# A four-layer transformer kernel with the order of its attention steps rewritten: x of odd steps normalised a step later, statistics ahead of roots, weights rounded in other steps, probabilities transposed and copied right behind the scores

## The chip, the cores and the metric

The program runs on the 8 cores of one Trainium2 chip. Each core works on 16 of the 128 sequences and nothing passes between cores. The time is the device time of the slowest core, in microseconds, and the median of the runs is quoted. Each core has a TensorE (PE, with its weight loads as PEld), a VectorE (DVE), a ScalarE (ACT), a GpSimd (POOL) and a SyncE (SP, which here issues all DMAs). Every engine works through its own list of instructions in order; an instruction whose semaphore isn't there yet holds up all that stand behind it on its engine.

## The reference

Each layer's result is added to x, 128 x 64 x 256 in float32. L0 and L3 are the same attention with different weights, L1 a cosine attention with a position bias from a small network, L2 a mixture of 8 experts with two shared chunks.

```python
# L0 and L3 (16 heads of 64, one key and value head, a null key in front)
xn = layernorm(x, g_in)
q = (xn @ Wq).reshape(b, n, H, DH).transpose(0, 2, 1, 3) * scale
k, v = split(xn @ Wkv)                        # null key and value put in front
sim = einsum('bhid,bjd->bhij', q, k) + bias   # causal and padding masks
out = einsum('bhij,bjd->bhid', softmax(sim), v).reshape(b, n, INNER) @ Wo
x = x + layernorm(out, g_out)
# L1: q = l2norm(q) * q_scale, k = l2norm(k) * k_scale, sim * 8, bias = MLP(position)
# L2: top 2 of 8 experts by a softmax router
y = sum_e weight[t, e] * (leaky(x @ w_gate[e]) * (x @ w_up[e])) @ w_down[e]
y = y + (leaky(x @ sw_gate) * (x @ sw_up)) @ sw_down
```

## The kernel before, in words

A core's 1024 tokens are 8 tiles of 128 tokens (two sequences of 64 each). The three attention layers make 24 attention steps, one for each tile and layer: steps 0 to 7 are L0, 8 to 15 are L1, 16 to 23 are L3. Between steps 15 and 16 stand the experts (L2), which run chunk by chunk and are not touched by the change, but for three constants in waits on weights.

Attention is a pipeline three steps deep. In step s, TensorE makes the values of step s-2 (`values`, L828, probabilities times v), the scores of step s (`scores`: the mask products L771 and 64 small products L786), the output projection of step s-2 (`out_projection`: L856 in three passes of 8 in L0 and L3, L847 in one pass in float32 in L1) and the transposes of the probabilities of step s-1 (`probs_transposed`, L806). Around these stand the "items": the work that makes q, k and v of a later pair of tiles m. An item is a tuple (kind, m, n, bank): xT transposes the normalised x, kv and q project it, kvt transposes keys and values, qs (L1 only) sums the squares of q per head and transposes the sums, kT transposes the normalised keys, pos and rows make L1's position bias. Items go through two PSUM banks, 0 (`pj_ps`) and 1 (the second half of `pt_ps`). The second half of the transposed probabilities goes through bank 1 too, so items of bank 1 and these transposes take turns. The table made by `schedule` gives each step three parts of items, and every engine runs through it in the same order: part 0, part 1, part 2.

The softmax of step s passes through four engines. VectorE adds the bias and takes the maximum (L1782, L1784; in L1 a product with the norms of q ahead, L1776), GpSimd subtracts it (`shift`, L1444), ScalarE takes the exponential (L1148), VectorE sums (L1789, L1792), GpSimd multiplies (`normalise`, L1452, its output is `pr`). Each of these runs twice, for two halves of the heads. TensorE transposes `pr` in the next step, ScalarE copies it (`take_probs`, L1156, out `prT`), and the step after that begins with `values`, whose result ScalarE takes (`take_out`, L1138, out `oT_high` or `oT_plain`); in L0 and L3 VectorE then makes `oT_low` (L1693). Then comes the output projection, its statistics on VectorE (`y_stats`, L1702 to L1708), the root on GpSimd (`norms`, L1417, L1418), a scaling on ScalarE (`scale_y`, L1144) and the sum into x (`finish_y`, L1438).

x of a coming tile is normalised five tiles ahead: in step s, VectorE takes the statistics of tile s+5 (`x_stats`, L1673, L1681), behind the root of the q norms (`query_norms`, L1717 to L1722, in odd steps of L1), GpSimd makes root and shift (L1418, L1426), and ScalarE ends the step with `normalised_x` (L1083), ahead of the next step's `take_out`. That holds for steps 0 to 10 and, two tiles at once in step 16, for 16 to 18. `prepare`, `round_gate`, `round_up`, `round_down` split weights into a high part (ScalarE) and a low part (VectorE or GpSimd, L1654, L1481).

"The scores' end" below is the end of step s's L786 products. A step is counted from the start of its `values`.

## Time and profile before

| what | us |
|---|---|
| median of 3 runs (468.04 to 468.17) | 468.09 |
| the profiled execution | 467.7 |
| its span on the slowest core, core 5 | 466.0 |
| spans of all cores | 458.9 to 466.0 |
| TensorE busy on core 5 | 387.2 (83%) |
| VectorE, ScalarE, GpSimd busy | 286.3, 215.4, 204.3 |
| DMA, mean rate | 35 GB/s |

The first part of the page shows busy time by engine, the second the span in 40 slices; there TensorE stands at nine tenths or more from slice 22 to 31, which are the experts (about 252 to 364 us), and at five to nine tenths in the attention steps. Its clock, in tenths of full speed, is at 9 or 7 there, that is at times on the lower of its two levels (1.2 and 2.4 GHz).

### The profile page before, as it was taken

The page shows a single profiled execution, that of the slowest core. Times are in us where ns is not written, and L with a number is a line of the kernel's source. Part 1 is how long each engine was busy: PE and PEld are TensorE (multiplying, and loading weights), DVE is VectorE, ACT ScalarE, POOL GpSimd, SP SyncE. Part 2 cuts the span into 40 slices and gives each one's busy share as a digit, 9 for nine tenths or more (in the row PEclk, how much of TensorE's full clock was granted, in tenths as well). Part 3 has the DMA queues.
Part 4 walks back from the last instruction along what each step waited for, and adds up shares of the span by engine and source line. Part 5 has one row for each costly group of instructions (what it writes and reads, how often), then busy time and mean ns, then how long its engine had stood idle before and what let it go on. Part 6 is the DMA issues. An engine that isn't in the chain of part 4 may idle for free.

```text
span 466.0 us, 10008 instructions; the slowest of 8 cores (458.9 to 466.0 us)
## 1 busy us (share of the span) xinstructions
PE 387.2 (83%) x3930; PEld 322.5 (69%) x3930; DVE 286.3 (61%) x629; ACT 215.4 (46%) x379; POOL 204.3 (44%) x289
## 2 busy tenths in 40 slices
PE   5778695988959759888698899999999787988773
PEld 5767584967739548676576577878789686877562
DVE  1465678667666683695977446747454435576772
ACT  3446456354654553646354425233534444555442
POOL 6673744455645533739676120003200333355752
PEclk9889899799997997999799999999999978999998
DMA  7774200002700200030002060000000000000000
GB/s 156 91 155 134 72 2 0 1 1 48 193 1 2 84 9 1 1 86 6 2 1 90 2 159 3 0 1 0 1 0 2 2 1 1 1 13 13 25 24 23
DMA packets 24966, 16.44 MB, mean 35 GB/s; under 512 B 11072, under 2 KB 24152, under 8 KB 24920
## 3 DMA queue, kind: packets, MB, share of 16 engines
q1 hardware_dynamic: 24920, 15.81, 14.2%
q8 instruction: 31, 0.51, 0.5%
q14 instruction: 15, 0.12, 0.1%
HBM read 14.75 MB, written 1.06 MB: 34 GB/s over the span
## 4 chain that ended last, share of the span: by engine, by line
PE 43%; issue 19%; DVE 14%; ACT 10%; POOL 10%; DMA 2%; SPq 1%; POOLq 0%; DVEq 0%; ACTq 0%
PE y_ps L856 8%; PE pj_ps L706 6%; PE y_ps L847 5%; PE sc_ps L927 4%; PE pt_ps L927 4%; PE pt_ps L706 3%; POOL ex L1444 3%; ACT oT_high L1138 2%; PE pv_ps L828 2%; DVE sc L1782 2%; DMA wo_landing<-in_L_cond_wg 2%; DVE den L1789 2%; POOL xy_rstd L1418 2%; PE pv_ps L958 2%; ACT prT L1156 2%
## 5 line engine op out<-in xcount | busy, mean ns | idle before, releaser
L1444 POOL TENSOR_TENSOR ex<-sc,mx 128x520 f32<-128x520 f32 x48 | 50.7, 1057 | 108.8 <-DVE mx L1784 106.5
L1452 POOL TENSOR_TENSOR pr<-ex,rc 128x512 f32<-128x512 f32 x48 | 50.2, 1046 | 39.8 <-DVE rc L1792 39.7
L1148 ACT ACTIVATE ex<-ex 128x520 f32<-128x520 f32 x48 | 30.5, 635 | 64.4 <-POOL ex L1444 64.4
L1789 DVE TENSOR_REDUCE den<-ex 128x8 f32<-128x520 f32 x48 | 33.3, 693 | 43.0 <-ACT ex L1148 42.8
L847 PE MATMUL y_ps<-wo_landing,oT_plain 128*128 128x256 f32 x128 | 35.5, 440 | 10.4 <-ACT oT_plain L1138 7.3
L847 PEld LDWEIGHTS y_ps<-wo_landing,oT_plain 128*128 128x128 f32 x128 | 27.8, 223 | 17.7 <-issue 8.4
L856 PE MATMUL y_ps<-wo_high,oT_high 128*128 128x256 f32 x120 | 20.7, 321 | 18.1 <-ACT oT_high L1138 15.1
L1784 DVE TENSOR_REDUCE mx<-sc 128x8 f32<-128x520 f32 x48 | 33.4, 695 | 1.6
L828 PE MATMUL pv_ps<-prT,vD 64*64 64x512 f32 x192 | 27.0, 634 | 7.5 <-ACT prT L1156 4.2
L856 PEld LDWEIGHTS y_ps<-wo_high,oT_high 128*128 128x128 f32 x120 | 17.4, 216 | 22.5 <-ACT oT_high L1138 18.5
L1156 ACT ACTIVATE prT<-pt_ps 128x512 f32<-128x512 f32 x48 | 26.0, 591 | 9.4 <-PE pt_ps L806 9.3
L1782 DVE TENSOR_TENSOR sc<-sc_ps,bias_late 128x512 f32<-128x512 f32 x32 | 22.0, 687 | 13.1 <-PE sc_ps L786 12.4
L806 PE MATMUL pt_ps<-ident,pr 128*128 128x128 f32 x192 | 26.0, 273 | 2.8 <-ACT kvT L1100 2.8
L806 PEld LDWEIGHTS pt_ps<-ident,pr 128*128 128x128 f32 x192 | 21.6, 140 | 4.4 <-issue 4.0
L1230 ACT ACTIVATE hid_high<-qT_odd 128x512 fp32r<-128x512 f32 x20 | 12.6, 629 | 25.4 <-PE y_ps L958 22.7
L1486 POOL TENSOR_TENSOR wo_low<-wo_landing,wo_high 128x1024 fp32r<-128x1024 f32 x2 | 4.8, 2404 | 43.4 <-ACT wo_high L1060 43.4
L1878 DVE TENSOR_TENSOR qT_odd<-qT_odd,pt_ps 128x512 f32<-128x512 f32 x20 | 13.7, 686 | 14.2 <-PE pt_ps L927 14.1
L1891 DVE TENSOR_TENSOR hid_low<-qT_odd,hid_high 128x512 fp32r<-128x512 f32 x20 | 13.8, 688 | 12.4 <-ACT hid_high L1230 12.4
L1438 POOL TENSOR_TENSOR X<-X,yc 128x256 f32<-128x256 f32 x24 | 17.6, 731 | 6.6 <-ACT yc L1144 6.6
L1693 DVE SCALAR_TENSOR_TENSOR oT_low<-pv_ps,vectors_early,oT_high 128x512 fp32r<-128x512 f32 x16 | 11.3, 746 | 12.8 <-ACT oT_high L1138 12.8
L856 PE MATMUL y_ps<-wo_low,oT_high 128*128 128x256 f32 x120 | 18.9, 306 | 0.0
L1083 ACT ACTIVATE xn<-X,xy_shift,xy_rstd 128x256 f32<-128x256 f32 x13 | 7.8, 599 | 23.5 <-POOL xy_shift L1426 23.5
(374 smaller groups left out, 1158.1 us busy)
## 6 DMA issues: line engine op xcount, KB each, us to landing
wq_landing<-in_L_cond_Wq SPq DMA_DIRECT2D x3, 1024.0 KB, 6.8
X<-in_x SPq DMA_DIRECT2D x4, 256.0 KB, 6.2
wo_first<-in_L_cond_Wo SPq DMA_DIRECT2D x1, 1024.0 KB, 8.4
wo_landing<-in_L_cond_Wout SPq DMA_DIRECT2D x1, 1024.0 KB, 8.3
wq_landing<-in_L_cond_w_gate SPq DMA_DIRECT2D x2, 512.0 KB, 10.3
w_down_landing<-in_L_cond_w_down SPq DMA_DIRECT2D x1, 1024.0 KB, 5.8
wq_landing<-in_L_cond_w_up SPq DMA_DIRECT2D x2, 512.0 KB, 4.9
wo_landing<-in_L_cond_Wo SPq DMA_DIRECT2D x1, 1024.0 KB, 7.4
```

Of the source, the lines that this page charges most:

```text
L706: last = nc.tensor.matmul(dst, w[:, k, cols], x[:, k, :], start=(i == 0), stop=(i == len(steps) - 1))
L806: last = nc.tensor.transpose(prT_ps[:, n, :], pr[:, s % 2, n].rearrange("p k j -> p (k j)"), ident[:, :])
L828: last = nc.tensor.matmul(pv_ps[c * DH:(c + 1) * DH, b, :], vD[row, m % 3, t * SEQ + b, :], prT[row, :, b * S:(b + 1) * S], start=True, st ...
L847: last = nc.tensor.matmul(y_bank(s), oT_plain[:, n, :], wo_raw["L1"][:, n, :], start=(n == 0), stop=(n == NP - 1))
L856: last = nc.tensor.matmul(y_bank(s), outs[:, n, :], weights[:, n, :], start=(part == n == 0), stop=(part == 2 and n == NP - 1))
L927: last = nc.tensor.matmul(bank, lhsT, rhs, start=(n == 0), stop=(n == len(steps) - 1))
L1156: nc.scalar.activation(prT[:, part, :], prT_ps[:, part, :], ACT.Copy).then_inc(prT_ready, 1)
L1444: tt(ex[:, k], sc[:, k], mx[:, k].unsqueeze(2).to_broadcast([P, NP, S + 1]), ALU.subtract).then_inc(shifted, 1)
L1452: tt(pr[:, s % 2, :, k, :], ex[:, k, :, 0:S], rc[:, k].unsqueeze(2).to_broadcast([P, NP, S]), ALU.mult).then_inc(pr_ready, 1)
L1782: tt(sc[:, k, :, 0:S], sc_ps[:, k], W[layer(s)]["bias"][:, k], ALU.add).then_inc(scores_used, 1)
L1784: nc.vector.tensor_reduce(mx[:, k], sc[:, k], AX_X, ALU.max).then_inc(max_ready, 1)
L1789: linked(nc.vector.tensor_reduce(den[:, k], ex[:, k], AX_X, ALU.add))
```

## The change

No computation is added or taken away. What changes is the order, on all five engines.

1. TensorE transposes the probabilities of step s-1 right behind the scores of step s (before: behind the output projection and the items of part 1). ScalarE copies them right behind `take_out`. The waits on banks follow.
2. In even steps the item (q, m, 1) moves from part 1 to part 0, ahead of the output projection.
3. ScalarE normalises the x of an odd step in the step behind it, ahead of its exponentials. That of even steps stays at the end.
4. VectorE takes the statistics of y and x ahead of the root of the q norms.
5. The four `pos` items go to steps 2, 3, 5 (part 1) and 5 (before: 1, 2, 4, 5), and their vector work with them.
6. Weights: ScalarE's rounding stands ahead of the exponentials instead of at the end; the gate weights are rounded in steps 6 and 7 (before: 8 and 9, their low part 10 and 11), the up weights in 13 and 14 (before: 14 and 15). GpSimd's low parts come in eight pieces of half the size, two in each of steps 12 to 15, one ahead of `normalise`. SP loads the gate weights ahead of the position bias, and the up weights ahead of the down weights.

```diff
 def even_step(m):
-    return [[], [("q", m, 1, 0)], [("q", m, 2, 0), ("q", m, 3, 1)]]
+    return [[("q", m, 1, 0)], [], [("q", m, 2, 0), ("q", m, 3, 1)]]
...
-    for at, entry in ((1, ("pos", 0, 0, 0)), (2, ("pos", 1, 0, 0)), (4, ("pos", 2, 0, 0)), (5, ("pos", 3, 0, 0))):
-        plan[at][2].append(entry)
+    for at, n in ((2, 0), (3, 1), (5, 3)):
+        plan[at][2].append(("pos", n, 0, 0))
+    plan[5][1].insert(0, ("pos", 2, 0, 0))
...
@@ sync
+            sp.wait_ge(prep_ready, 2)
+            for k in range(KC):
+                sp.dma_start(w_gate[:, k], ...).then_inc(w_gate_landed, 16)
             bank, count = freed("pos", 3)
             sp.wait_ge(item_free[bank], count)
             sp.dma_start(rel_dram, rel_sb).then_inc(rel_stored, 16)
...
@@ tensor
-                elif at not in (PRO, END) and bank and due(at - 1, at) and (kind, m, n, bank) in PARTS[at][2]:
+                elif at not in (PRO, END) and bank and due(at - 1, at):
                     pe.wait_ge(prT_ready, 2 * at)
...
                 scores(s)
+                if due(s - 1, s):
+                    probs_transposed(s - 1)
                 items(s, 0)
                 if due(s - 2, s):
                     out_projection(s - 2)
                 items(s, 1)
-                if due(s - 1, s):
-                    probs_transposed(s - 1)
                 items(s, 2)
...
@@ scalar
                 if due(s - 2, s):
                     take_out(s - 2)
+                if due(s - 1, s):
+                    take_probs(s - 1)
                 items(s, 0)
                 if due(s - 3, s):
                     scale_y(s - 3)
+                if s % 2 == 0 and s and alone(s - 1):
+                    normalised_x(x_tile_at(s - 1)[0], s - 1)
+                if s == 2:
+                    for k in range(KC):
+                        prepare("L1", "kv", k)
+                if s in (3, 4):
+                    prepare("L1", "q", s - 3)
+                if s in (6, 7):
+                    round_gate(s - 6)
+                if s in (11, 12):
+                    round_down(s - 11)
+                if s in (13, 14):
+                    round_up(s - 13)
+                if s in (1, 4):
+                    pos_exponential(s // 4)
                 exponential(s, 0)
                 items(s, 1)
-                late = s % 2 and not cosine(s)
-                if not late:
-                    exponential(s, 1)
-                if due(s - 1, s):
-                    take_probs(s - 1)
-                if late:
-                    exponential(s, 1)
-                if s in (1, 3):
-                    pos_exponential(s // 2)
+                exponential(s, 1)
                 items(s, 2)
-                for tile in x_tile_at(s):
-                    normalised_x(tile, s)
+                if s % 2 == 0 or not alone(s):
+                    for tile in x_tile_at(s):
+                        normalised_x(tile, s)
...
@@ gpsimd
+            def weights_low(s, n):
+                if s in (12, 13):
+                    down_low(2 * (s - 12) + n)
+                if s in (14, 15):
+                    up_low(2 * (s - 14) + n)
...
                 if due(s - 3, s):
                     finish_y(s - 3)
+                weights_low(s, 0)
                 for k in range(2):
                     normalise(s, k)
...
+                weights_low(s, 1)
...
@@ vector
                 for k in range(2):
                     sums(s, k)
-                for kind, m, n, bank in ITEMS[s]:
-                    if (kind, n) == ("qs", 1):
-                        query_norms(m)
                 if due(s - 2, s):
                     y_stats(s - 2)
                 if x_tile_at(s):
                     x_stats(x_tile_at(s), s)
+                for kind, m, n, bank in ITEMS[s]:
+                    if (kind, n) == ("qs", 1):
+                        query_norms(m)
...
-                if s in (10, 11):
-                    gate_low(s - 10)
+                if s in (6, 7):
+                    gate_low(s - 6)
```

Two places in the order of the instructions. First TensorE in step 7, from the mask products of the scores to the last product of kv (the 64 products of the scores stand between the first two rows and are left out here). Before:

```order
L771 MATMUL sc_ps<-maskb,sequence 64x512 x4
...
L748 MATMUL pt_ps<-bias_late,reverse 128x512
L680 MATMUL pj_ps<-ident,xn 128x128 x4
L723 MATMUL pt_ps<-sq,pair_ones 32x512 x4
L856 MATMUL y_ps<-wo_high,oT_high 128x256 x8
L856 MATMUL y_ps<-wo_low,oT_high 128x256 x8
L856 MATMUL y_ps<-wo_high,oT_low 128x256 x8
L729 MATMUL pj_ps<-ident,sums_sb 128x128 x4
L706 MATMUL pt_ps<-xT_even_high,wkv_inner_high 128x256 x2
...
L806 MATMUL pt_ps<-ident,pr 128x128 x8
```

After, the same stretch (lines are three lower in the changed file: L803 is `probs_transposed`, L853 the output projection, L720 the sums of squares):

```order
L768 MATMUL sc_ps<-maskb,sequence 64x512 x4
...
L803 MATMUL pt_ps<-ident,pr 128x128 x8
L745 MATMUL pt_ps<-bias_late,reverse 128x512
L677 MATMUL pj_ps<-ident,xn 128x128 x4
L720 MATMUL pt_ps<-sq,pair_ones 32x512 x4
L853 MATMUL y_ps<-wo_high,oT_high 128x256 x8
```

The transposes moved ahead of two items and the output projection. The items with `pt_ps` are in bank 1, which the transposes fill just before.

Second ScalarE from the last items of step 9 to the exponentials of step 10. Before (L1083 is `normalised_x`, L1048 `round_gate`, L1138 `take_out` of step 8, L1156 `take_probs` of step 9):

```order
L1108 ACTIVATE kU<-pj_ps 128x256
L1083 ACTIVATE xn<-X,xy_shift,xy_rstd 128x256
L1048 ACTIVATE wq_outer_high<-wq_landing 128x1024
L1138 ACTIVATE oT_plain<-pv_ps,vectors_late 128x8x64 x2
L1144 ACTIVATE yc<-yc,xy_rstd 128x256
L1148 ACTIVATE ex<-ex 128x520
L1114 ACTIVATE qT_even<-pj_ps 128x512
L1117 ACTIVATE sq<-qT_even 128x512
L1148 ACTIVATE ex<-ex 128x520
L1156 ACTIVATE prT<-pt_ps 128x512 x2
```

After (L1135 is `take_out`, L1153 `take_probs`, L1111 a copy of q, L1141 `scale_y`, L1080 `normalised_x`):

```order
L1105 ACTIVATE kU<-pj_ps 128x256
L1135 ACTIVATE oT_plain<-pv_ps,vectors_late 128x8x64 x2
L1153 ACTIVATE prT<-pt_ps 128x512 x2
L1111 ACTIVATE qT_even<-pj_ps 128x512
L1114 ACTIVATE sq<-qT_even 128x512
L1141 ACTIVATE yc<-yc,xy_rstd 128x256
L1080 ACTIVATE xn<-X,xy_shift,xy_rstd 128x256
L1145 ACTIVATE ex<-ex 128x520 x2
```

`take_out` now stands first in the step, and the odd step's `normalised_x` ahead of the exponentials.

## Rows read from the trace of the kernel before

**Rows 1.** Windows view, stretches of steps: length, busy by engine (instructions), clock, DMA.

```profile
36.80:118.80 82.00, 65.35 (x831) 56.35 (x830) 58.84 (x121) 43.16 (x76) 40.96 (x50) 0.94 0.12 33
118.80:151.30 32.50, 26.49 (x297) 21.74 (x296) 21.16 (x53) 16.62 (x30) 17.63 (x28) 0.89 0.22 65
151.30:186.30 35.00, 25.80 (x286) 20.82 (x285) 21.39 (x54) 17.20 (x30) 14.71 (x22) 0.90 0.10 31
186.30:213.50 27.20, 23.41 (x277) 18.85 (x276) 21.03 (x49) 15.89 (x28) 15.59 (x22) 1.00 0.15 40
213.50:237.10 23.60, 19.21 (x223) 14.60 (x222) 17.33 (x42) 11.36 (x20) 18.57 (x22) 0.86 0.01 2
237.10:364.00 126.90, 123.14 (x759) 98.64 (x758) 73.03 (x152) 50.70 (x90) 23.91 (x28) 1.00 0.09 24
364.00:466.00 102.00, 77.95 (x1047) 67.36 (x1046) 58.28 (x117) 45.58 (x81) 48.08 (x64) 0.93 0.04 12
```

**Rows 2.** Waits of TensorE: total us, times, longest us.

```profile
PE y_ps L856 <- ACT oT_high L1138: 15.1, 12, 4.5
PE y_ps L847 <- ACT oT_plain L1138: 7.3, 5, 5.1
PE pj_ps L734 <- DVE wo_landing L1609: 4.4, 1, 4.4
PE y_ps L847 <- DVE yc L1708: 3.1, 1, 3.1
PE y_ps L856 <- issue: 2.9, 1, 2.9
```

**Rows 3.** Timeline of ScalarE, step 10: start, us, instruction [idle before, releaser].

```profile
170.99 0.60 ACT L1083 ACTIVATE xn<-X,xy_shift,xy_rstd 128x256 f32<-128x256 f32 x1 [4.03 <-POOL xy_shift L1426]
171.49 1.04 ACT L1048 ACTIVATE wq_outer_high<-wq_landing 128x1024 fp32r<-128x1024 f32 x1
172.44 1.24 ACT L1138 ACTIVATE oT_plain<-pv_ps,vectors_late 128x512 f32<-128x512 f32 x2
```

**Rows 4.** Windows of L856 (length, PE, PEld, clock, DMA): steps 4, 6 and 18.

```profile
81.00:87.00 6.00, 5.49 (x24) 5.19 (x24) 0.50 0.01 3
109.60:112.90 3.30, 3.13 (x24) 2.93 (x24) 1.00 0.31 70
391.60:396.20 4.60, 4.43 (x24) 4.26 (x24) 0.66 0.02 4
```

**Rows 5.** Windows of L847, the same columns: steps 10, 11 and 14.

```profile
173.70:180.50 6.80, 6.59 (x16) 5.03 (x16) 0.56 0.01 2
190.80:194.60 3.80, 3.72 (x16) 2.96 (x16) 1.00 0.00 0
228.00:235.00 7.00, 6.66 (x16) 5.07 (x16) 0.55 0.01 2
```

**Rows 6.** Groups by line, 151.3 to 186.1: busy us, mean ns, idle before.

```profile
L1444 POOL TENSOR_TENSOR ex<-sc,mx 128x520 f32<-128x520 f32 x4 | 4.2, 1055 | 7.2 <-DVE mx L1784 7.2
...
L1789 DVE TENSOR_REDUCE den<-ex 128x8 f32<-128x520 f32 x4 | 2.8, 692 | 8.1 <-ACT ex L1148 8.1
...
L1148 ACT ACTIVATE ex<-ex 128x520 f32<-128x520 f32 x4 | 2.5, 630 | 3.0 <-POOL ex L1444 3.0
...
L1156 ACT ACTIVATE prT<-pt_ps 128x512 f32<-128x512 f32 x4 | 2.1, 588 | 0.0
...
L723 PE MATMUL pt_ps<-sq,pair_ones 128*32 128x512 f32 x8 | 1.1, 605 | 0.0
```

**Rows 7.** Timeline of VectorE, steps 21 and 22: `oT_low`.

```profile
425.52 1.41 DVE L1693 SCALAR_TENSOR_TENSOR oT_low<-pv_ps,vectors_late,oT_high 128x512 fp32r<-128x512 f32 x2 [2.68 <-ACT oT_high L1138]
...
433.48 1.40 DVE L1693 SCALAR_TENSOR_TENSOR oT_low<-pv_ps,vectors_late,oT_high 128x512 fp32r<-128x512 f32 x2
```

**Rows 8.** Timeline of VectorE, step 9: two instructions of the root.

```profile
164.99 0.92 DVE L1720 TENSOR_TENSOR root_a<-root_b 128x32 f32<-128x32 f32 x1
...
166.39 0.19 DVE L1720 TENSOR_TENSOR root_a<-root_b 128x32 f32<-128x32 f32 x1
```

More of the change, by code:

```diff
@@ L127, in items_until @@
     return sum(len(ITEMS[slot]) for slot in SLOTS[:SLOTS.index(at)])
-def items_until_transposes(at):
-    return items_until(at) + sum(len(part) for part in PARTS[at][:2])
 def freed(kind, m, n=0):
@@ L620, in _ @@
                              ).then_inc(w_up_landed, 16)
-            sp.wait_ge(up_split, KC)
+            sp.wait_ge(y_done, NT)
+            sp.dma_start(w_down, a["L2_cond_w_down"].rearrange("e m n -> m e n")).then_inc(w_down_landed, 16)
+            sp.wait_ge(up_split, 2 * KC)
             load_q_weights("L3")
@@ L1477, in keys, with down_low, up_low @@
                    w["nk"].unsqueeze(1).unsqueeze(1).to_broadcast([P, 2, 2, DH]), ALU.subtract).then_inc(kd_ready, 1)
-            def round_low(n, parts, whole, rounded, done):
-                pool.wait_ge(rounded, n + 1)
-                tt(parts[1], whole, parts[0].bitcast(F32), ALU.subtract).then_inc(done, 1)
+            def down_low(n):
+                part = slice(n * E // 4, (n + 1) * E // 4)
+                pool.wait_ge(down_rounded, n // 2 + 1)
+                tt(down_parts[1][:, part], w_down[:, part], down_parts[0][:, part].bitcast(F32), ALU.subtract).then_inc(down_split, 1)
+            def up_low(n):
+                k, part = n // 2, slice(n % 2 * E // 2, (n % 2 + 1) * E // 2)
+                pool.wait_ge(up_rounded, k + 1)
+                tt(up_parts[1][:, k, part], w_up[:, k, part], up_parts[0][:, k, part].bitcast(F32), ALU.subtract).then_inc(up_split, 1)
+            def weights_low(s, n):
[3 more added lines that the diff above has]
+                    up_low(2 * (s - 14) + n)
             def out_low(name, half):
@@ L1514, in step @@
                         keys(m)
-                if s in (12, 13):
-                    half = slice((s - 12) * E // 2, (s - 11) * E // 2)
-                    round_low(s - 12, [part[:, half] for part in down_parts], w_down[:, half], down_rounded, down_split)
-                if s in (14, 15):
-                    round_low(s - 14, [part[:, s - 14] for part in up_parts], w_up[:, s - 14], up_rounded, up_split)
+                weights_low(s, 1)
             first_constants()
@@ L1816, in step @@
                     pos_start(0)
-                if s in (2, 3, 4):
-                    prepare("L1", ("kv", "q", "q")[s - 2], (0, 0, 1)[s - 2])
                 if s == 2:
-                    prepare("L1", "kv", 1)
+                    for k in range(KC):
+                        prepare("L1", "kv", k)
+                if s in (3, 4):
+                    prepare("L1", "q", s - 3)
                 if s in (4, 5):
                     null_key(s - 4)
-                if s in (10, 11):
-                    gate_low(s - 10)
+                if s in (6, 7):
+                    gate_low(s - 6)
                 if s == MOE_TILES - 2:
```

39 lines of the change are left out of this document (12 added, 27 removed).

## The prediction

> **What bounds the kernel now.** I read the windows by stretches of steps first, then TensorE's waits, then timelines around the longest of them. In the windows [rows 1] the reader is to see that the experts (237.1 to 364.0 us) are full: TensorE is busy for 123.14 of 126.9 us, so nothing in this change can shorten them. The attention stretches are not: 65.35 of 82.0 us (steps 1 to 6), 26.49 of 32.5 (steps 7, 8), 25.80 of 35.0 (9, 10), 23.41 of 27.2 (11, 12), 19.21 of 23.6 (13, 14), 77.95 of 102.0 in L3. VectorE, the third column, is never fuller than TensorE, so no engine is the bound there: each step is a chain through four engines.
>
> The waits [rows 2] name what TensorE lacks. The out projection waits for `oT_high` (15.1 us, 12 times) and for `oT_plain` (7.3 us, 5 times), once more for 2.9 us with the releaser not seen, once 4.4 us for VectorE's copy of the position network, and once 3.1 us for `yc`. ScalarE's timeline of step 10 [rows 3] shows the first cause: `normalised_x` stands idle for 4.03 us on GpSimd's shift, then takes 0.60 us, the rounding of the q weights behind it 1.04 us, and only then does `take_out` (1.24 us) start, though the values were long there. Every even step of L0 and L1 begins so, because x of the odd step is last in VectorE's and GpSimd's list.
>
> The windows of the out projection show a second price. In step 6, at clock 1.00, its 24 products of L856 take 3.13 us; in step 4, after a wait, the clock is 0.50 and they take 5.49; in step 18 it is 0.66 and 4.43 us [rows 4]. For L847 it is 3.72 us at 1.00 (step 11), 6.59 at 0.56 (step 10), 6.66 at 0.55 (step 14) [rows 5]. So a stop ahead of the out projection is paid for twice: TensorE runs the lower level, 1.2 GHz, behind it.
>
> **What goes.** The 18 waits for `oT` sum to 15.1 + 7.3 + 2.9 = 25.3 us; short ones of 0.3 us remain as hand-over, 18 x 0.3 = 5.4, so 20 can go. The slow products give back 5.49 - 3.13 = 2.36 (steps 4 and, alike by my estimate, 8: 4.7), 2.87 in step 10, 2.94 in step 14, 1.30 in step 18: 11.8. The position wait is 4.4, `yc` 3.1 (in the changed order y's statistics no longer stand behind the root of the q norms). Total 39 us. It is an upper figure: it supposes that nothing is late next.
>
> **What takes its place, stretch by stretch.** I followed the changed order on all five engines with the durations of the old trace, starting each instruction at the later of its engine and its inputs.
>
> Steps 1 to 6. In steps 4 and 6 `take_out` starts with the values; about 4.7 us of waiting and slow products go per such step, and the 4.4 of the position network too. Against it stand the position's exponential ahead of the softmax in step 1 (TensorE then waits 2.6 us for a later `kvT`), the item pos 2 behind `xT_low` in step 5 (3.1) and a later x (1.8). Net +7 us.
>
> The pairs of L1. What is late next is the chain of q norms, since the items of bank 1 (the sums of squares, and `rows`) now wait for `take_probs`: y and x statistics, GpSimd's root and shift, x 0.60, `take_out` 1.24, two copies of 0.588 [rows 6], squares 1.1, the out projection 3.72, transposed sums, the root, three VectorE passes of 0.69 for each half (L1789 has the same tile as the maxima), the shift 1.06, the exponential 0.63, the sum 0.69. With the smaller copies and sums between them my following gives 28 to 29 us for a pair, whichever it is. Before, the pairs took 32.5, 35.0 and 27.2: +4, +6, -1. Steps 13 and 14 hold no x of a next pair; there the transposes ahead of the out projection wait for `pr`, and `front(0, 0)` waits for the last x: 24.6 against 23.6, -1.
>
> Experts: 0. Gate and up weights are loaded and split earlier than now, and 126.9 us is TensorE's own work. The gate load moved ahead of the position bias on SP's queue: it has no waiter before the experts, and the bias behind it lands, by my following, with 4 us to spare; without that cover the step that needs the bias is late by the difference, which I bound between 0 and 8 us.
>
> L3. Only parts 1 and 3 act. Step 18 loses its wait of 2.9 and its 1.30 of slow products, about 4 together; step 19 gets 1.2. The last steps are then VectorE's: `oT_low` starts 7.96 us apart in steps 21 and 22, waiting 2.68 us for ScalarE in the first [rows 7]; `oT_low` 1.41, four passes at 0.69, 0.5 of waiting, two sums at 0.9 and y statistics 1.2 make 7.7, and I put 8.1 with the hand-overs. Together +6.5.
>
> Edits costed at nothing: the weights' rounding (1.04 each) ahead of the exponentials in steps 6, 7 and 11 to 14, and GpSimd's pieces (1.2 by the size of its other operations) ahead of `normalise`. They are hidden because TensorE meets `pr` of step s-1 only behind the scores of step s; in the old trace `pr(9)` is ready some 1.5 us before the mask products of step 10, and the scores come on top. If that cover were gone each would cost its 1.04 to 1.2 us, 14 pieces, about 15 us. A piece below nothing is excluded: they moved no work off an engine.
>
> Sum: 7 + 4 + 6 - 1 - 1 + 0 + 6.5 = 21.5. Hand-following misses the semaphore hand-overs, 0.05 to 0.1 us at some 15 places per pair or twice that per stretch, and I keep one stretch at the lower clock: -3.5. Gain 18 us. Against the profiled execution of 467.7 us (span 466.0) that is 449.7; the median of the runs is 468.09, so 450.1. I take 450.0.
>
> **The rivals.** A: everything named goes and nothing takes its place, 468 - 39 = 429. For it: the waits are large and single. Against it: in all stretches but L3 the chain through the q norms is nearly as long as the pair. If half of what I put in its place is hidden, 438 is the end.
>
> B: the odd steps give it back. For it: the sum over both halves waits 8.1 us for `ex` in 35 us, GpSimd's shift 7.2 us for `mx`, the exponential 3.0 for the shift [rows 6]; these engines are chained so tightly that an `ex` pushed back by two copies and x is late by as much. Against it: in steps 10 to 14 the old order had the same work ahead of it, only as a wait. Half the gain: 458 to 459.
>
> D: the change does not do what it says; the stop moves from the out projection to the transposes and to x. For it: the same amount of serial work stands in each pair. Against it: the 4.03 us of idle ScalarE [rows 3] is not work. 467.
>
> C, slower. Transposes are now between scores and out projection. Ahead of the first exponential ScalarE has two copies (1.18), x (0.60) and a rounding (1.04), 2.8 us more than before, while `pr` of the step was ready only about 1.5 us ahead of the scores. Where `pr(s-1)` ends behind the scores' end of step s, TensorE stops in front of the transposes and drops to the lower level: 1.3 us of wait and 0.7 of slow products, 2 us in each of 22 steps, 44 against 39 saved: 473. It decides from the point where the pushed-back softmax is not done within the next step's values and scores. Against it: the copies stand there in half of the steps already by the time `ex` is wanted, since GpSimd's shift ends later than they do.
>
> E: contention on VectorE. The same root operation of 128x32 takes 0.92 us once and 0.19 us a little later in step 9 [rows 8]. With the statistics ahead of the roots, GpSimd's norms run beside root operations, as do its pieces of the weights, and the low part of the gate weights beside the softmax of steps 6 and 7. Some 0.7 us on each of 7 chains of the L1 pairs' roots is 5 us: 455. The Trainium skill has such a rule (SBUF — State Buffer, "SBUF: two separate sides"): a VectorE operation with two inputs in SBUF and a GpSimd operation hold one pair of ports exclusively, and the loser blocks for the whole instruction. The pair of rows agrees with it, as 0.73 us more is less than one operation of GpSimd of about a microsecond.
>
> **How the numbers follow.** Forecast 450, chance 0.53, by itself 444 to 456. A .10, B .17, E .10, C .06, D .04. All but C and D, 0.90, are faster by over 0.2%; 0.2%, 0.9 us, is about what a measurement of this kernel can tell from no change. D is the same, 0.04; C slower, 0.06. For the range, the low end 438 takes half of A in; the high end 461 takes in B and E and part of the 8 us of a late bias; out stay the rest of A, D and C, about 0.2.
>
> **What the profile after would show.** Right, step by step: waits of the out projection for `oT` near 0.3 us each, all windows of its 24 products near 3.13 us; no idle time before x in even steps; the L1 pairs 28 to 29 us; transposes of steps 9 to 14 without waits for `pr` beyond 1 us; sums of squares waiting for `prT`; experts at 126.9; `oT_low` in L3 some 8.1 us apart. Wrong: the transposes waiting for `normalise` in more than a few steps (C), the clock below 0.9 in the L1 stretches, roots of over 0.4 us on the mean (E), the position bias landing late, or pairs of over 31 us (B).

## The result, and the profile after

The changed kernel took 460.13 us (median of 4 runs, 458.75 to 461.39) against 468.13: a ratio of 0.984, interval 0.981 to 0.986. It is faster, clear of the noise, and inside the range of 438 to 461, but by 8 us (under 2%) where 18 were forecast. The ratios here and below take in only runs in which both dies of the chip kept pace, so a kernel whose dies are both slowed by the clock still counts. The profiled execution took 460.57, its span 458.6 (before 467.7 and 466.0). The view of all cores tells more than the median:

```profile
core 0: 457.3 us, clock 0.901
core 1: 457.2 us, clock 0.903
core 2: 440.1 us, clock 0.965
core 3: 440.6 us, clock 0.957
core 4: 440.0 us, clock 0.965
core 5: 441.2 us, clock 0.961
core 6: 458.6 us, clock 0.898
core 7: 456.7 us, clock 0.903
```

Four cores end 17 us ahead of the other four, with the same program. The reader is to see the second column: the late cores were granted 0.90 of the clock, the early ones 0.96, as all cores of the kernel before (0.945 to 0.963). The windows of core 6, by stretches that answer to [rows 1] (counted from the mask products; then two windows of 15 us), show where:

```profile
33.20:105.70 72.50, 62.77 (x835) 54.24 (x838) 59.29 (x120) 44.88 (x79) 41.77 (x50) 0.98 0.18 50
105.70:137.20 31.50, 26.74 (x300) 20.33 (x296) 21.98 (x50) 15.17 (x27) 15.80 (x25) 0.89 0.25 70
137.20:171.60 34.40, 27.35 (x288) 22.13 (x284) 23.22 (x61) 18.34 (x33) 19.25 (x30) 0.84 0.11 32
171.60:199.70 28.10, 26.97 (x280) 21.66 (x276) 18.44 (x47) 17.14 (x30) 14.69 (x19) 0.81 0.00 1
199.70:226.20 26.50, 20.99 (x230) 14.80 (x225) 18.57 (x43) 12.25 (x21) 18.23 (x23) 0.77 0.01 2
226.20:363.30 137.10, 134.71 (x750) 108.70 (x742) 70.50 (x150) 49.01 (x87) 22.97 (x30) 0.86 0.09 22
363.30:458.60 95.30, 76.34 (x1047) 66.83 (x1046) 58.11 (x117) 46.12 (x81) 48.12 (x64) 0.95 0.04 13
...
315.00:330.00 15.00, 15.00 (x73) 11.82 (x72) 8.64 (x22) 7.67 (x14) 6.46 (x6) 0.81 0.00 0
330.00:345.00 15.00, 15.00 (x85) 12.01 (x84) 6.82 (x11) 4.19 (x8) 0.00 (x0) 0.99 0.01 1
```

and the same stretches of core 3, an early one:

```profile
33.30:106.10 72.80, 63.92 (x836) 56.10 (x838) 59.55 (x120) 44.81 (x79) 41.40 (x49) 0.95 0.17 45
106.10:136.50 30.40, 25.65 (x300) 19.83 (x296) 21.95 (x50) 15.17 (x27) 15.78 (x25) 0.94 0.25 72
136.50:170.50 34.00, 26.95 (x288) 21.94 (x284) 23.18 (x61) 18.16 (x33) 18.98 (x29) 0.85 0.10 32
170.50:195.60 25.10, 23.06 (x284) 18.84 (x280) 18.43 (x47) 17.01 (x30) 13.56 (x18) 1.00 0.01 1
195.60:220.70 25.10, 18.17 (x226) 13.09 (x222) 18.59 (x43) 12.41 (x21) 19.68 (x26) 0.89 0.01 2
220.70:345.90 125.20, 122.66 (x754) 98.77 (x746) 70.93 (x150) 48.55 (x87) 23.26 (x30) 0.99 0.09 24
345.90:440.60 94.70, 75.40 (x1047) 65.92 (x1046) 57.97 (x117) 46.16 (x81) 48.11 (x64) 0.96 0.04 13
```

On core 6 the clock stands at 0.81, a third value beside the two levels that the prediction knew, from 169 to 330 us (on cores 0, 1, 6 and 7 it begins within 0.3 us of the same time from the start; TensorE drops to 0.50 once in between, from 223 to 226 us on core 6). It falls over steps 11 to 15 and most of the experts, and ends inside them, with TensorE busy for 15.00 us of 15 on both sides of the end. Step 15 and the experts take 137.1 us there and 125.2 on core 3.

The change itself did what it says. TensorE's waits on core 3 (us in total, times, longest), against [rows 2]:

```profile
PE pt_ps L803 <- POOL pr L1448: 6.7, 6, 1.9
PE pj_ps L886 <- POOL X L1434: 5.0, 1, 5.0
...
PE pt_ps L803 <- DVE ksb L1746: 3.4, 2, 2.0
...
PE pt_ps L745 <- issue: 3.3, 1, 3.3
...
PE pj_ps L677 <- ACT xn L1080: 2.8, 2, 1.5
PE y_ps L853 <- DVE yc L1713: 2.7, 1, 2.7
PE pt_ps L720 <- issue: 2.6, 3, 1.5
...
PE pj_ps L853 <- ACT oT_high L1135: 1.4, 1, 1.4
...
PE pj_ps L731 <- DVE xT_even_low L1735: 0.9, 1, 0.9
...
PE y_ps L844 <- ACT oT_plain L1135: 0.8, 1, 0.8
...
PE y_ps L853 <- ACT oT_high L1135: 0.4, 1, 0.4
```

Ahead of the out projection TensorE waits 1.4 + 0.8 + 0.4 = 2.6 us for `oT`. The 1.4 (into `pj_ps`, the last projection of all) stood there before as well and is not in the 25.3 us of [rows 2], so these 25.3 are 1.2 now. New are waits at the transposes (L803: 6.7 for `pr`, half of it in L3, and 3.4 behind VectorE's copies of the keys), at `rows` in step 7 (L745, 3.3), at `xT` (L677), at the squares (L720) and for `yc` near the end of L3 (L853, 2.7).

### The profile page after: what moved, and what is told of

It reads as the page before. It is cut to its first block, busy times and chain, and to the rows that moved or that the text cites. A ratio compares the mean times of both kernels' runs of the same rounds, so it can differ in the third digit from the quotient of the medians.

```text
span 458.6 us, 10019 instructions; the slowest of 8 cores (440.0 to 458.6 us)
## 1 busy us (share of the span) xinstructions
PE 399.2 (87%) x3930; PEld 329.8 (72%) x3930; DVE 285.6 (62%) x629; ACT 217.7 (47%) x379; POOL 204.0 (44%) x293
## 4 chain that ended last, share of the span: by engine, by line
PE 35%; issue 19%; POOL 11%; DVE 4%; ACT 2%; POOLq 0%; DVEq 0%; ACTq 0%
PE y_ps L844 7%; PE sc_ps L924 5%; PE pt_ps L924 4%; POOL ex L1440 4%; POOL pr L1448 3%; PE pj_ps L703 2%; PE pv_ps L955 2%; PE y_ps L853 2%; PE pv_ps L825 2%; PE y_ps L955 2%; PE pt_ps L703 2%; PE pt_ps L803 1%; PE sc_ps L783 1%; POOL xy_rstd L1414 1%; POOL wo_low L1494 1%
## 5 line engine op out<-in xcount | busy, mean ns | idle before, releaser
L1794 DVE TENSOR_REDUCE den<-ex 128x8 f32<-128x520 f32 x48 | 33.2, 691 | 23.8 <-ACT ex L1145 23.5
L1153 ACT ACTIVATE prT<-pt_ps 128x512 f32<-128x512 f32 x48 | 26.5, 597 | 25.7 <-PE pt_ps L803 25.7
L803 PE MATMUL pt_ps<-ident,pr 128*128 128x128 f32 x192 | 27.6, 286 | 10.0 <-POOL pr L1448 6.1
L803 PEld LDWEIGHTS pt_ps<-ident,pr 128*128 128x128 f32 x192 | 21.4, 144 | 12.6 <-issue 9.1
L825 PE MATMUL pv_ps<-prT,vD 64*64 64x512 f32 x192 | 28.7, 671 | 1.4 <-ACT prT L1153 1.4
L853 PEld LDWEIGHTS y_ps<-wo_high,oT_high 128*128 128x128 f32 x120 | 17.2, 212 | 7.8 <-ACT oT_high L1135 4.4
L853 PE MATMUL y_ps<-wo_high,oT_high 128*128 128x256 f32 x120 | 19.7, 312 | 3.2 <-DVE yc L1713 2.7
L703 PE MATMUL pj_ps<-xT_even_high,wq_outer_high 128*128 128x256 f32 x76 | 16.6, 302 | 3.8 <-ACT kvT L1097 3.2
L853 PE MATMUL y_ps<-wo_low,oT_high 128*128 128x256 f32 x120 | 18.1, 297 | 0.0
L853 PE MATMUL y_ps<-wo_high,oT_low 128*128 128x256 f32 x120 | 17.3, 288 | 0.7 <-DVE oT_low L1698 0.7
## 6 DMA issues: line engine op xcount, KB each, us to landing
wo_first<-in_L_cond_Wo SPq DMA_DIRECT2D x1, 1024.0 KB, 10.3
```

The lines of the kernel that those rows point to most:

```text
L703: last = nc.tensor.matmul(dst, w[:, k, cols], x[:, k, :], start=(i == 0), stop=(i == len(steps) - 1))
L803: last = nc.tensor.transpose(prT_ps[:, n, :], pr[:, s % 2, n].rearrange("p k j -> p (k j)"), ident[:, :])
L825: last = nc.tensor.matmul(pv_ps[c * DH:(c + 1) * DH, b, :], vD[row, m % 3, t * SEQ + b, :], prT[row, :, b * S:(b + 1) * S], start=True, st ...
L853: last = nc.tensor.matmul(y_bank(s), outs[:, n, :], weights[:, n, :], start=(part == n == 0), stop=(part == 2 and n == NP - 1))
L1153: nc.scalar.activation(prT[:, part, :], prT_ps[:, part, :], ACT.Copy).then_inc(prT_ready, 1)
L1794: linked(nc.vector.tensor_reduce(den[:, k], ex[:, k], AX_X, ALU.add))
```

## The experiments

Two questions: where the attention's gain came from and went, and what the stretches at 0.81 are. Of the second, theory L says that the denser order brings them, theory U that the moved load of the up weights does, theory H that the chip or the moment does; later a theory T was added (the transposes behind the scores in L1). "Long" below is a stretch at 0.81 of some 160 us on a pair of cores, read from each core's mean clock (0.91 or less against 0.93 to 0.98), or from the trace where there is one. Each ratio is to the kernel before on the same chip; where the record has none, times stand alone.

**First four kernels (one chip).** (The result above is from a chip that isn't known.) In the changed kernel, ScalarE's x of step 9 at the end of its step again:

```diff
-                if s % 2 == 0 and s and alone(s - 1):
+                if s % 2 == 0 and s and alone(s - 1) and s != 10:
...
-                if s % 2 == 0 or not alone(s):
+                if s % 2 == 0 or s == 9 or not alone(s):
```

> The changed kernel with one edit: ScalarE's normalised_x of step 9 stands at the end of step 9 again, ahead of take_out of step 10. Theory L (load): on cores 0, 1, 6 and 7 the clock went to 0.81 at 169 us because no stop of TensorE was left ahead of it. With a stop of some 4 us back at the start of step 10, followed by a stretch at 0.50, no core shows 0.81, and the time is what the free cores show (span 441, with around 2 us outside it: 443) plus 4 of stop and 3 of slow products: about 450. Rival U (the up weights' load, now at 150 to 160 us beside steps 8 and 9, brings it): 0.81 stays on several cores, time 462 to 465. Rival H (chance of the chip, no cause in the order): 0.81 on some cores or not, and on the kernel before as often.

Measured 445.83, ratio 0.956 (0.953 to 0.959), no long stretch, spans 439.5 to 443.3 in the profiled execution. That looked like theory L, but the stop that should have come back did not: the spans are those of the early cores of the changed kernel (440.0 to 441.2). So the run could not tell the theories apart; it shows that x of step 9 has room on either side in the changed order, and, as nearly as any run here, what the change is worth without 0.81: 20.3 us (the changed kernel itself had a long stretch in each of its 15 runs).

SyncE's load of the up weights held back (theory U):

```diff
             sp.wait_ge(gate_split, KC)
+            sp.wait_ge(scores_used, 2 * 12)
             for k in range(KC):
                 sp.dma_start(w_up[:, k], ...
```

> The changed kernel with SyncE's load of the up weights held back to the end of the scores of step 11 (about 190 us instead of 150). Theory L: 0.81 stays on several cores from about 169 us, time 459 to 462 as the changed kernel. Rival U: no core at 0.81, time about 443 (the rounding of these weights stands in step 13, the load has 10 us of room).

Measured 454.34, ratio 0.975 (0.971 to 0.978), and 9 us more than the one above. The edit brought a stop of its own, which ScalarE's timeline shows:

```profile
187.77 1.06 ACT L1063 ACTIVATE down_high<-w_down_landing 128x1024 fp32r<-128x1024 f32 x1 [10.29 <-DMA w_down_landing<-in_L_cond_w_down]
```

The down weights stand behind the up weights on SyncE's queue, and step 11 rounds them ahead of its exponentials. As a test of U it is void, as no kernel had a long stretch here; U falls further down, where kernels that don't move this load (the kernel before, and parts 1 to 3 alone) have them. It prices that new place of the rounding: one late load there stops all engines, 10.3 us of wait for 9 of time.

Part 1 alone, and part 3 alone, on the kernel before:

> The kernel before with part 1 alone: transposes behind the scores, copies behind take_out. The stops of even steps stay (x of odd steps still ahead of take_out), but TensorE does 1.1 us of transposes in each before it stops. Theory L: stops remain, no core at 0.81; time 460 to 465. If the transposes now wait for normalise in many steps: 470 or more.

Measured 456.18, ratio 0.978 (0.975 to 0.981), 4 us below the 460 to 465 expected.

> The kernel before with part 3 alone: x of an odd step normalised in the next step ahead of its exponentials. The waits for oT in even steps go (about 18 us) with their slow products (about 9). If nothing takes their place 441; with the q norms' chain late next, 452 to 456. Theory L: where the stops at 157 to 177 us are gone, cores with 0.81 appear, and the time is 460 to 465 instead. Rivals U and H: none at 0.81.

Measured 453.20, ratio 0.973 (0.968 to 0.978), within the 452 to 456. Neither, nor any of the seven runs of the kernel before, had a long stretch on that chip.

**Next four (another chip).**

> The changed kernel itself, word for word, on one chip with its variant that keeps x of step 9 at the end of the step. Theory L (the order of the changed kernel brings the 0.81): cores at 0.81 for some 160 us again, 459 to 461, 14 us above the variant. Theory H (the chip or the moment brings it, not this order): no long stretch at 0.81, all spans near 441, 444 to 446 as the variant.

Measured 459.87 (449.73 to 462.30), long stretches in 4 of 4 runs. The run at 449.73 has a trace: only cores 4 and 5 were at 0.81, from 54 to 212 us, that is over attention, and ended at 444.4 and 447.8 us, where the other cores ended at 439.9 to 445.5.

> The changed kernel with x of step 9 at the end of step 9, once more, beside the changed kernel. Theory L: 445 to 447 with no long stretch at 0.81. Theory H: the same as the changed kernel within 1 us, whichever state both are in; if the chip brings it, this one has long stretches at 0.81 too and 459 to 461.

Measured 458.85 (444.78 to 460.97), long stretches in 3 of 4 runs: the kernel that had none on the last chip. The kernel before had them in 3 of 7 here, at 477 to 478 instead of 465 to 466. So they are not brought by the change alone, and the attempt above hadn't removed them. H holds so far as that.

> The kernel before with part 4 alone: statistics of y and x ahead of the root of the q norms. By the forecast the 3.1 us wait for yc in step 14 goes, and x of steps 9 and 11 comes 2.4 to 3 us earlier, which shortens the stop ahead of the out projection in steps 8, 10 by as much: 6 to 9 us faster, 458 to 460 where before has 466. If it only moves the wait to the roots (scores' product with qr late): within 1 us of before.

Measured 459.40, ratio 0.985 (0.980 to 0.991), as expected; one run of four had a long stretch, at 468.65. Its windows of steps 7 and 8 and of 9 and 10 (29 us each at clock 1.00, against 32.5 and 35.0):

```profile
116.60:145.50 28.90, 24.49 (x300) 19.29 (x296) 20.81 (x53) 16.67 (x31) 17.76 (x28) 1.00 0.17 46
145.50:174.60 29.10, 22.90 (x291) 18.77 (x287) 21.76 (x54) 17.24 (x31) 14.79 (x21) 1.00 0.11 38
```

> The kernel before with parts 1, 2 and 3 (transposes and copies behind the scores, the q item ahead of the out projection, x of odd steps a step later), without the moved statistics, position items and weights. Alone part 1 brought 10 us and part 3 brought 13 on the last chip. If they are independent 23: 443. If both take the same stops away, some 17: 449. Theory L: where stops of steps 8 to 10 are gone, long stretches at 0.81 may come and put 12 on it: 460.

Measured 457.29 (454.39 to 461.17), long stretches in 6 of 6 runs, on one to two pairs. Its six early cores span 437.7 to 441.2: parts 1 to 3 bring all that the whole change brings (440.0 to 441.2).

**Next four (the first chip again): where do steps 9 and 10 lose?** Part 3 alone runs them in 27.4 us, parts 1 to 3 in 33.0. The windows of steps 7 and 8, then 9 and 10, of part 3 alone:

```profile
115.10:147.90 32.80, 26.76 (x300) 20.74 (x296) 21.16 (x53) 17.60 (x32) 19.40 (x33) 0.91 0.20 58
147.90:175.30 27.40, 23.45 (x291) 19.09 (x287) 22.32 (x54) 16.49 (x30) 13.12 (x16) 0.98 0.14 40
```

and of parts 1 to 3:

```profile
107.20:135.10 27.90, 23.96 (x304) 19.25 (x300) 18.94 (x47) 14.13 (x26) 14.46 (x24) 1.00 0.33 81
135.10:168.10 33.00, 24.67 (x292) 19.69 (x288) 23.99 (x63) 19.98 (x35) 17.97 (x25) 0.90 0.10 33
```

Theory K put this on bank 1 (the transposes behind the scores wait for VectorE's copies of keys and values, and the squares for the copied probabilities). The test left the transposes late in steps 9 to 15, and with them ScalarE's copies and the item (q, m, 1), which the cut below leaves out:

```diff
+def early(s):
+    return s < 9 or s >= MOE_TILES
...
-                if due(s - 1, s):
+                if due(s - 1, s) and early(s):
                     probs_transposed(s - 1)
```

> The kernel before with parts 1 to 3, but with transposes and copies left behind the second items in steps 9 to 15, and the q item with them. Theory K (the wait of odd L1 steps comes from bank 1: transposes behind the scores wait for VectorE's copies of keys and values, the squares for the copied probabilities): steps 9 and 10 take 27.8 us as with part 3 alone (33.1 with parts 1 to 3), 11 and 12 take 27.2 (27.6), 13 and 14 22.5 (24.1); spans of the cores at full clock 432 to 434 against 439.5, time 436 to 439. Rival: the gains of part 3 alone in steps 9 and 10 came from the longer stop ahead of them; then 439 again. If cores stand at 0.81 for some 160 us over the experts, these are 12 to 15 us longer and set the time.

Measured 444.01, ratio 0.953 (0.950 to 0.956), spans 440.0 to 442.8, where K had 436 to 439 and 432 to 434. Steps 9 and 10 take 33.2 us in its trace, not 27.8. Theory K falls, its rival stands (part 3 alone had its gain there from the longer stop ahead of it). TensorE in step 9 of this kernel, behind the scores (L686 is `xT`):

```profile
142.86 1.09 PE L686 MATMUL pj_ps<-ident,xn 128*128 128x128 f32 x4 [4.72 <-ACT xn L1091]
```

and ScalarE, which ends step 8 with that x:

```profile
142.12 0.60 ACT L1091 ACTIVATE xn<-X,xy_shift,xy_rstd 128x256 f32<-128x256 f32 x1 [1.76 <-POOL xy_shift L1439]
```

The changed kernel, core 3, at the same place:

```profile
139.72 1.06 PE L803 MATMUL pt_ps<-ident,pr 128*128 128x128 f32 x8 [1.89 <-POOL pr L1448]
142.28 0.63 PE L677 MATMUL pj_ps<-ident,xn 128*128 128x128 f32 x4 [1.50 <-ACT xn L1080]
144.36 1.93 PE L720 MATMUL pt_ps<-sq,pair_ones 128*32 128x512 f32 x8 [1.45 <-issue]
```

Take the transposes away and the three waits (4.84 us) become one of 4.72, for x of step 8. A shorter step 8 gives nothing back in step 9, since the end of step 8 on VectorE, GpSimd and ScalarE is what both wait for: the four steps 7 to 10 take 60.2 us with part 3 alone and 60.9 with parts 1 to 3. (With part 4 alone, which brings the statistics of x forward, they take 58.0: the two windows above.)

> The changed kernel with a stop of TensorE put in behind the scores of steps 8, 10 and 12, until VectorE has taken these scores (2.5 to 3 us each, and slow products behind it). Theory L (load): stretches at 0.81 come less often than in the kernels of the same call without stops (in the last call 3 of 44 pairs of cores against 20 of 56); spans at full clock 441 + 3 x 3 to 4 = 450 to 454, time 455. Theory H (chip alone): as often as in the others, and then 465 to 470.

The edit, behind the scores:

```diff
                 scores(s)
+                if s in (8, 10, 12):
+                    pe.wait_ge(scores_used, 2 * s + 2)
```

Measured 461.26, ratio 0.990 (0.988 to 0.993), 15 us above the 445.83 of the changed order without 0.81. The stops came out far longer than the 2.5 to 3 us expected, as VectorE was further behind than I had taken it:

```profile
PE pt_ps L803 <- DVE sc L1789: 21.9, 3, 9.2
```

Of 21.9 us of stops 15 reach the end. That is more than the 455 expected. None of these four kernels had a long stretch, so L and H stayed open.

> The kernel before with parts 1 to 4. Part 4 alone took 3 us off steps 7, 8 and 5 us off steps 9, 10 (stretches 31.9 to 28.9 and 34.8 to 29.4), and put 2 on 13, 14. If its gain is still to be had beside parts 1 to 3: spans 433 to 436 at full clock; if the chain through bank 1 sets these steps, as theory K says: within 1 us of 439.5.

Measured 445.76, ratio 0.956 (0.954 to 0.959), spans 440.7 to 444.2, where 433 to 436 were expected if part 4 still gained: nothing gained, or 1 to 2 us lost. Part 4 gains 7 us alone and none beside parts 1 to 3.

> The changed kernel, all of its six parts, but transposes and copies behind the second items in steps 9 to 15. Theory K: steps 9 and 10 go from 32.5 to 28 us, 13 and 14 from 25.2 to 23; spans at full clock 433 to 435 against 441. Rival (the weights' rounding ahead of the exponentials is what holds these steps): 438 to 441.

Measured 440.69, ratio 0.947 (0.944 to 0.951), spans 434.8 to 439.0. Steps 9 to 14 take 80.2 us (31.5, 24.8, 23.9) against 84.2 on core 3 of the changed kernel, 4 us less, in smaller pieces than theory K had it. It is 25 us faster than the kernel before.

**Three more (that chip, later): does the order bring the 0.81?**

> The changed kernel, once more, on one chip with the two below. Theory L and a chip that shows 0.81: in most runs at least one pair of cores has it, 457 to 461 us, while the kernel before has it in fewer runs. Theory H on such a chip: the kernel before has it in as large a share of its runs (then 476 to 478). On a chip without it both theories say 444 to 446.

> The changed kernel with the transposes of steps 9 to 15 left late, once more. Without long stretches at 0.81 in either: 440 to 443, some 4 us below the changed kernel. With them 453 to 457, and by theory L as often as the changed kernel, being as dense.

> The changed kernel with three stops of TensorE put in (behind the scores of steps 8, 10 and 12), once more: 461 without 0.81. Theory L on a chip that shows it: fewer pairs of cores with long stretches than the changed kernel. Theory H: as many, and then 472 or more.

The changed kernel: 459.42 (458.99 to 462.85), ratio 0.990 (0.986 to 0.994), long stretches in 7 of 7 runs. The variant with late transposes: 441.48, ratio 0.945 (0.942 to 0.947) in the runs without, long stretches in 2 of 6. One of these two, at 466.58, had two cores with a mean clock of 0.827 over 464.6 us and two with 0.881 and 0.887; it has no trace, but means as low as that need more than one stretch of 160 us. With stops: in 3 of 6, at 476, against 459 to 462 without. The kernel before: in 5 of 11, at 477 to 479, against 466 to 467. The densest kernel had them no oftener than the least dense, so L falls in the form that density alone brings them. Not in the form of the first expectation (no stop of TensorE left ahead): the variant with late transposes keeps a stop of 4.5 us in step 9, where the changed kernel has none over 1.9. Theory T was made up to fit.

**The last three (a third chip).**

> The kernel before with parts 1 to 3, once more, beside the same with late transposes in steps 9 to 15. If this chip and moment show long stretches at 0.81 at all: theory T and theory L both expect them in nearly every run (6 of 6 before), 454 to 461 us. If not, 443 to 445.

> The kernel before with parts 1 to 3 and late transposes in steps 9 to 15, once more (same density: 441 against 439.5 at full clock). Theory T: long stretches at 0.81 in a third to a half of the runs, as in the kernel before. Theory L: as often as in parts 1 to 3 with early transposes, in nearly every run.

> The changed kernel with late transposes in steps 9 to 15, a third time. Theory T: in at most half of the runs a long stretch at 0.81, median 441. Theory L: being the densest, in nearly every run, median 455.

Here all had them: parts 1 to 3 in 6 of 6 (456.30), with late transposes in 5 of 5 (448.96, ratio 0.960, 0.957 to 0.963), the variant of the changed kernel in 7 of 7 (457.94, ratio 0.979, 0.974 to 0.983), and the kernel before in 10 of 11, at 465.5 to 470.6. (These last two ratios hold 0.81 on both sides. The first one, 0.984, holds it in every run of the changed kernel, and on the other side in none of the cores that were profiled.) So this chip can't tell T from L: T had the orders with late transposes in half of their runs, as the kernel before, and the kernel before itself stood at 10 of 11. What falls is that early transposes are needed. What these traces give is the price. The variant of the changed kernel, core 0, whose clock is at 0.81 from 224 to 384 us, in step 15 with the experts:

```profile
217.00:358.70 141.70, 138.38 (x750) 111.92 (x743) 70.52 (x150) 48.76 (x87) 22.91 (x30) 0.82 0.08 21
```

Core 3 of the same execution, step 15 with the experts:

```profile
216.40:342.40 126.00, 122.31 (x754) 98.36 (x746) 70.33 (x150) 48.41 (x87) 23.14 (x30) 1.00 0.09 24
```

The kernel with parts 1 to 3 and late transposes, core 0, at 0.81 from 59 to 217 us, that is over attention alone; steps 1 to 6, and step 15 with the experts:

```profile
33.90:112.50 78.60, 69.61 (x836) 59.95 (x838) 59.87 (x121) 44.87 (x78) 42.19 (x52) 0.83 0.12 33
...
226.00:351.90 125.90, 122.15 (x750) 98.25 (x742) 72.26 (x151) 49.90 (x89) 24.11 (x29) 1.00 0.10 24
```

and steps 1 to 6 of that kernel without 0.81, on the chip before (its step 15 with the experts takes 125.9 us too):

```profile
34.10:109.00 74.90, 64.95 (x835) 56.44 (x838) 59.77 (x120) 44.57 (x78) 40.63 (x49) 0.93 0.10 27
```

Two stretches of one length: over attention it costs 446.5 - 440.1 = 6.4 us of span, since there TensorE has idle time to run into. The other costs 454.7 - 435.3 = 19.4, of which 141.7 - 126.0 = 15.7 lie in step 15 and the experts, where TensorE has hardly any. Even there the price is not the whole of the clock: by my estimate from these windows, the 119 us of that work that fell into the stretch took 134, 13% more, with the clock 19% lower.

## Why the prediction was wrong

The forecast by its own terms, against core 3 (full clock) and core 6 (0.81), both minus the kernel before:

| term | forecast | core 3 | core 6 |
|---|---|---|---|
| steps 1 to 6 | +7 | +10.1 | +10.4 |
| 7 and 8 | +4 | +2.1 | +1.0 |
| 9 and 10 | +6 | +1.0 | +0.6 |
| 11 and 12 | -1 | +2.1 | -0.9 |
| 13 and 14 | -1 | -1.5 | -2.9 |
| step 15 and experts | 0 | +0.7 | -11.2 |
| L3 | +6.5 | +7.3 | +6.8 |
| ahead of step 1, or hand-overs | -3.5 | +3.5 | +3.6 |
| sum | 18 | 25.4 | 7.4 |

(Stretches of [rows 1]; for steps 1 to 6 and for 15 with the experts the kernel before is counted from its mask products too, 82.9 and 125.9 us. 3.5 us ahead of step 1 is what core 5 of the kernel before started later than here; other cores of it ended 2 to 7 us earlier. By medians of the undisturbed cores the gain is 461.7 - 440.4 = 21 us, and 20.3 in the variant above that had no long stretch. Rounding leaves 0.1 in the sum of core 3.)

The result lies inside the range by luck: terms that came out better than forecast met a loss that no term and no rival held.

**The step that failed is "Experts: 0".** It said that nothing could shorten them, which held, and left out that the same work could be granted less clock. On the cores that set the time they took 137.1 us. The slowest core's 7.4 us of gain is core 3's 25.4 less 11.9 there, and 6 in steps 7 to 14 and L3. "I keep one stretch at the lower clock" was the only charge for the clock in the sum, and it knew the level 1.2 GHz alone. The Trainium skill has the very rule (TensorE: Matmul & The Clock Gate, "Part 1: The HAM clock gate"): a peak-current limiter takes a die to 13/16 of the clock once three of its cores run dense matmuls, and holds it while the load lasts. The value agrees, 13/16 = 0.8125 against 0.81. Who gets it doesn't: here it came in pairs of cores (0 and 1, 6 and 7, not 2 to 5). Nor does how long: it ended at 330 us inside the experts, and the kernel before ran eight cores through them at 1.00.

**What was off in the terms.** Steps 9 and 10 brought 1.0 instead of 6 (3.4 on core 4 of the same execution, which took 31.6): I took the pair as 28 to 29 us wherever it stands, by the chain of q norms. What decides in step 9 is x of step 8, the last instruction of an even step on ScalarE, ahead of the next step's `take_out` and copies, and a step 8 that is shorter only meets it earlier; the runs above show it as three waits of 4.84 us or one of 4.72. So the prediction moved x of the odd steps out of the way and left that of the even steps where it stood.

Step 7 has the same stop: `rows` (L745) waits 3.33 us for the bank that ScalarE's copies empty, behind `take_out` and behind x of step 6 (the copies end at 111.68 us). Parts 1 to 3 alone have 2.35 there. The difference comes from part 6. VectorE now splits gate weights (L1659) at the end of step 6, and beside it GpSimd's first instruction of the root takes 1.10 us (the median of this line is 0.23); x and all behind it come that much later:

```profile
106.49 1.19 DVE L1659 TENSOR_TENSOR wq_outer_low<-wq_landing,wq_outer_high 128x1024 fp32r<-128x1024 f32 x1
...
106.66 1.10 POOL L1413 TENSOR_SCALAR xy_var<-xy_mv 128x2 f32<-128x2 f32 x1 [0.35 <-DVE xy_mv L1686]
...
111.78 1.10 PE L745 MATMUL pt_ps<-bias_late,reverse 128*128 128x512 f32 x2 [3.33 <-issue]
```

Steps 7 and 8 take 27.9 us with parts 1 to 3, as forecast, but 30.4 on core 3 of the changed kernel and 29.2 on core 4: 2.1 and 3.3 instead of 4. 1.0 of it is this stop; on core 3 another 1.2 are slow products behind it.

Steps 11 to 14 are the work of parts 4 to 6. Parts 1 to 3 take 27.6 and 24.1 us for the two pairs, near the forecast. With part 4 (core 2):

```profile
167.80:193.60 25.80, 23.07 (x284) 18.84 (x280) 19.00 (x47) 15.57 (x28) 13.32 (x19) 1.00 0.16 42
193.60:220.80 27.20, 18.66 (x226) 13.41 (x222) 20.16 (x44) 12.65 (x22) 19.70 (x24) 0.87 0.01 2
```

Part 4 takes 1.8 from the first pair and puts 3.1 on the second; the changed kernel with parts 5 and 6 as well has 25.1 and 25.1. Which edit gives these 2.8 us back isn't shown. Steps 1 to 6 gave 3 more: the wait of the item pos 2 behind `xT_low`, put at 3.1, is 0.9 on core 3 (L731 in the waits above), but 2.0 on core 6, which gained as much; so 1 to 2 us of the 3 have this cause, and the rest isn't found. L3 was 6.5 against 7.3, steps 13 and 14 -1 against -1.5, with the 5.0 us for `front(0, 0)` (the first transposes of x for the experts, L886) named beforehand. (The rounding of 1.04 us in [rows 3], which the prediction calls one of the q weights, is of the gate weights, in the same tile.)

**The rivals.** C (transposes wait for `pr`) happened in size 6.7 us over six steps, 1.9 at most, not 2 us in 22. E happened in two places and not in seven: GpSimd's 1.10 us in step 7 above, and one of the twelve operations L1725 of 128x32 on core 3, 1.31 us in step 13 beside a piece of GpSimd's weights; the others take 0.19 to 0.22.

```profile
208.45 1.27 POOL L1478 TENSOR_TENSOR down_low<-w_down_landing,down_high 128x512 fp32r<-128x512 f32 x1
...
208.46 1.31 DVE L1725 TENSOR_TENSOR root_a<-root_b 128x32 f32<-128x32 f32 x1
```

The kernel before has three of 0.92 in the same line and one of 1.10 in GpSimd's, so this is no loss against it, only one that moved.

B had the right place, the odd steps, and the right size, half the gain, with another cause. D and A fell: the waits for `oT` went, and some 39 us were not to be had. Of the signs of being wrong two came: a clock below 0.9 in the L1 stretches (0.85 in steps 9 and 10 of core 3, 0.81 on core 6) and pairs of over 31 us (34.0). No rival had the level 0.81.

**What stays open.** What brings long stretches. Beside the kernel before, on the chips and moments that showed any but where not all did, the changed kernel had them in 11 of 11 runs and the kernel before in 8 of 18: so much speaks for a share of the order. Counted by T over these two sets of runs, orders with transposes behind the scores in L1 and no stops put in had them in 20 of 21, with stops in 3 of 6, and the others (the kernel before, part 4 alone, late transposes) in 11 of 28. T was made up from these runs, so that is no test of it. Against T and L alike stands where they begin: in the eight profiled executions that have one, at 54 to 60, 133, 156, 165 to 170, 192 or 224 us, and what begins at 54 us can't come from an order in steps 9 to 15 (136 us on). The moment has a large share: the same chip showed no long stretch in 52 runs of nine kernels, and later in 17 of 30 runs of four, and on the third chip 28 of 29 runs had them.

## What to carry to other kernels

Before a gain in one stage is booked, ask what TensorE's clock may do in the stage that is full: a fifth less clock for 160 us cost 6 us where TensorE waits and up to 19 where it doesn't. So read every core's clock and span, and not the median alone. Parts that remove the same stop don't add (10, 13 and 7 us alone, 20 together), and a shortened step gains only up to the instruction that ends it on the other engines. An edit that is costed at nothing beside a full engine can still hold up a neighbour on a chain that sets the step (the split of the gate weights, 1 us in step 7). The best order here left parts 1 and 2 out in steps 9 to 15, where they cost 4 us, and was 5.3 to 5.5% faster than the kernel before in the runs without a long stretch.

## What the runs showed of the hardware

A stretch at 0.81 of the clock comes in pairs of cores (0 and 1, 2 and 3, and so on), and on the four cores of the changed kernel it began within 0.3 us of the same time from the start. In other executions pairs began apart (at 54, 165 and 192 us in one), or all eight cores within 1 us (at 59 us). Where long, it lasted alike whatever the load, in all eight executions that have a trace: 161 us here (169 to 330), 158 from 59 to 217, 160 from 224 to 384; the untraced run at 466.58 is the exception, or had more than one. It went on behind a stop of TensorE of 4.0 us (core 6, ahead of `front(0, 0)`), with 3.4 us at the lower level in it. Short ones of 2 to 15 us also came (at 63, 107, 181 and 193 to 225 us of several kernels), at no price that could be read.

VectorE and GpSimd hold each other up in single instructions: 0.92 or 1.31 us for a VectorE operation of 128x32 that takes 0.19 otherwise, beside GpSimd operations of 1.08 and 1.27 us, and 1.10 us for one of GpSimd's that takes 0.23 otherwise, beside one of VectorE's of 1.19.
